# Expert stage of a transformer block written out: one weight load a tile, four up-projection banks, six homes for gathered rows

## The edit

The four-tile loops of all five engines become straight code over 43 tiles. Up weights, up biases, down weights and down bias of an expert are one array, and a tile takes one load of it into a ring of four; biases are read from there. A tile's load is issued right after the store of the tile four before it. The conversion and the split of the up weights take one instruction each, and so does the bias addition of the output rows. Gate and product halves of a chunk share a bank, four banks in turn, with one semaphore. Gathers read their indices from the slot table itself and have six homes; six are issued ahead, and the side work on GpSimd follows.

```diff
-            def load_first(t):
-                j, k, _, _ = t
-                rows = owner_rows(j)
-                if not (isinstance(j, int) and j < WEIGHT_RING):
-                    sp.wait_ge(e_wlo, CR * (j - 1))
-                    sp.sem_inc(wait_holder, 1)
-                sp.dma_start(e1_sb[k], expert1_rows[rows, :]).then_inc(e_w1[k], 16)
...
+            def load_weights(j):
+                rows = ds(sp.value_load(owner[0:1, j:j + 1], min_val=0, max_val=E - 1) * P, P)
+                sp.dma_start(ew_sb[j % WEIGHT_RING], expert_rows[rows, :]).then_inc(e_w[j % WEIGHT_RING], 16)
+
+            def store_rows(j):
+                sp.dma_start(slot_y_tiled[:, j * SUB:(j + 1) * SUB, :], ys_sb[:, j % 2, :, :]).then_inc(e_st[j % 2], 16)
...
-            with sp.Fori(0, TURNS) as i:
-                for n in range(WEIGHT_RING):
-                    load_first(expert_tile(i, n + WEIGHT_RING))
-                    store(expert_tile(i, n))
-                    load_second(expert_tile(i, n + WEIGHT_RING))
...
+            load_weights(0)
+            load_weights(1)
             sp.wait_ge(i_map, 1)
-            sp.wait_ge(e_x[0], 16 * SUB)
...
+            load_weights(2)
+            load_weights(3)
+            for j in range(EXPERT_TILES):
+                sp.wait_ge(e_yev, j + 1)
+                store_rows(j)
+                if j + WEIGHT_RING < EXPERT_TILES:
+                    load_weights(j + WEIGHT_RING)
...
-            def gather_rows(j, u):
-                pool.wait_ge(e_tr, j + 1)
-                nc.gpsimd.tensor_copy(idx_st[:, u, :], slot_token[:, ds(j * SUB, SUB)]).then_inc(e_idx, 1)
-                pool.wait_ge(e_idx, j + 1)
...
+            def gather_rows(j):
+                if j >= ROW_RING:
+                    pool.wait_ge(e_tr, j - ROW_RING + 1)
                 for s in range(SUB):
-                    nc.gpsimd.indirect_dma_start(xs_sb[:, u, s, :], None, xn_rows,
-                                                 bass.IndirectOffsetOnAxis(ap=idx_st[:, u, s:s + 1], axis=0)).then_inc(e_x[u], 16)
+                    nc.gpsimd.indirect_dma_start(xs_sb[j % ROW_RING][:, s, :], None, xn_rows,
+                                                 bass.IndirectOffsetOnAxis(ap=slot_token[:, j * SUB + s:j * SUB + s + 1], axis=0)
+                                                 ).then_inc(e_x[j % ROW_RING], 16)
...
+            for j in range(ROW_RING):
+                gather_rows(j)
+            pool.wait_ge(b_evac, B_ITEMS + RING)
+            for j in range(ROW_RING, EXPERT_TILES):
+                gather_rows(j)
+                if j - ROW_RING < SIDE_PAIRS:
+                    prepare(j - ROW_RING)
...
+            def weight_high(j):
+                k = j % WEIGHT_RING
+                act.wait_ge(e_w[k], 16 * (j // WEIGHT_RING) + 16)
+                nc.scalar.activation(e1_hi[:, j % 2, :], ew_sb[k][:, 0:2 * HR], ACT.Copy).then_inc(e_whi, 1)
...
+            rows_high(0)
+            for j in range(EXPERT_TILES):
+                if j + 1 < EXPERT_TILES:
+                    weight_high(j + 1)
+                expert_gate(j, 0)
+                if j + 1 < EXPERT_TILES:
+                    rows_high(j + 1)
+                expert_gate(j, 1)
+                expert_gate(j, 2)
...
+            def expert_act(j, c):
+                m = CR * j + c
+                dve.wait_ge(e_gate, m + 1)
+                nc.vector.scalar_tensor_tensor(eact[:, j % 2, c, :], bank[UP_BANKS[m % 4]][:, SLOTS:2 * SLOTS],
+                                               ew_sb[j % WEIGHT_RING][:, W_BIAS + c:W_BIAS + c + 1],
+                                               egate[:, m % 4, :], ALU.add, ALU.mult).then_inc(e_act, 1)
...
+            weight_low(0)
+            rows_low(0)
+            for j in range(EXPERT_TILES):
+                if j >= 2:
+                    expert_rows(j - 2)
+                if j + 1 < EXPERT_TILES:
+                    weight_low(j + 1)
+                expert_act(j, 0)
+                if j + 1 < EXPERT_TILES:
+                    rows_low(j + 1)
+                expert_act(j, 1)
+                expert_act(j, 2)
+            expert_rows(EXPERT_TILES - 2)
+            expert_rows(EXPERT_TILES - 1)
...
+            def expert_up(j, c):
+                m, u = CR * j + c, j % 2
                 if c == 0:
-                    pe.wait_ge(e_xlo, j + 1 + RING)
-                pe.wait_ge(e_wlo, m + 1 + RING * CR)
-                pe.wait_ge(e_gate, m + 1)
+                    pe.wait_ge(e_lo, 2 * j + 2)
+                if m >= 3:
+                    pe.wait_ge(e_act, m - 2)
...
+            for j in range(EXPERT_TILES):
+                for c in range(CR):
+                    expert_up(j, c)
+                    if c == 0 and j + 1 < EXPERT_TILES:
+                        slot_transposes(j + 1)
+                    if j:
+                        expert_down(j - 1, c)
```

More of the change, by code:

```diff
@@ L42 @@
 PAIRS = BATCH // 2
-E_PAIRS = EXPERT_TILES // 2
 CHUNK = 8
@@ L50 @@
 WEIGHT_RING = 4
-E_TURNS = (EXPERT_TILES - 2) // WEIGHT_RING
+ROW_RING = 6
+UP_BANKS = (4, 5, 6, 7)
 C_ID = 0
@@ L75, with block_kernel @@
 R_ALL = R_BS2 + D
-W1_ALL = 2 * HR + 2 * CR
-W2_ALL = CR * D + D
-def block_kernel(nc, x, w1, w2, ws1, ws2, expert1, expert2, wr, consts, bias_cols, bias_rows, out):
+W_BIAS = 2 * HR
+W_DOWN = W_BIAS + 2 * CR
+W_DBIAS = W_DOWN + CR * D
+W_ALL = W_DBIAS + D
+def block_kernel(nc, x, w1, w2, ws1, ws2, expert, wr, consts, bias_cols, bias_rows, out):
     fp32, fp32r, fp16 = mybir.dt.float32, mybir.dt.float32r, mybir.dt.float16
@@ L93, in block_kernel @@
     slot_y_tiled = slot_y.rearrange("(t p) d -> p t d", p=P)
-    expert1_rows = expert1.rearrange("e p h -> (e p) h")
-    expert2_rows = expert2.rearrange("e p h -> (e p) h")
+    expert_rows = expert.rearrange("e p h -> (e p) h")
     ctx = ExitStack()
@@ L156, in block_kernel @@
         slot = sb("slot", [P, TOP, TILES], u32)
-        ended = scratch[:, 2 * W1_ALL:2 * W1_ALL + EXPERT_TILES * E]
+        ended = scratch[:, ET:ET + EXPERT_TILES * E]
         owner_f = sb("owner_f", [P, EXPERT_TILES])
@@ L184, in block_kernel @@
         spare = sT[:, 1, :, :].rearrange("p t s -> p (t s)")
-        e1_sb = [scratch[:, 0:W1_ALL], scratch[:, W1_ALL:2 * W1_ALL], spare[:, 2 * W2_ALL:2 * W2_ALL + W1_ALL],
-                 cst[:, C_BEFORE:C_BEFORE + W1_ALL]]
+        w4_sb = sb("w4_sb", [P, W_ALL])
+        ew_sb = [scratch[:, 0:W_ALL], scratch[:, W_ALL:2 * W_ALL], spare[:, 0:W_ALL], w4_sb[:, :]]
         e1_hi, e1_lo = sb("e1_hi", [P, 2, 2 * HR], fp32r), sb("e1_lo", [P, 2, 2 * HR], fp32r)
[L188 to L192, removed]
+        xs_two = sb("xs_two", [P, 2, SUB, D])
+        xs_four = cst[:, C_BEFORE:C_BEFORE + 4 * SUB * D].rearrange("p (u s d) -> p u s d", u=4, s=SUB)
+        xs_sb = [xs_two[:, 0], xs_two[:, 1]] + [xs_four[:, u] for u in range(4)]
         xsT_hi, xsT_lo = sb("xsT_hi", [P, 2, SLOTS], fp32r), sb("xsT_lo", [P, 2, SLOTS], fp32r)
-        egate = gate_sb[:, :, 0:SLOTS]
+        egate = gate_sb[:, :, :].rearrange("p a (b s) -> p (a b) s", s=SLOTS)
         ys_sb = sb("ys_sb", [P, 2, SUB, D])
@@ L219, in block_kernel @@
         i_st, i_high, i_pool, i_mm, i_map = sems("i_st", "i_high", "i_pool", "i_mm", "i_map")
[L221 to L224, removed]
+        e_x = [sem(f"e_x{u}") for u in range(ROW_RING)]
+        e_st = sems("e_st0", "e_st1")
+        e_w = [sem(f"e_w{k}") for k in range(WEIGHT_RING)]
+        e_tr, e_xhi, e_whi, e_lo = sems("e_tr", "e_xhi", "e_whi", "e_lo")
+        e_up, e_gate, e_act, e_y, e_yev = sems("e_up", "e_gate", "e_act", "e_y", "e_yev")
         e_side, wait_holder = sems("e_side", "wait_holder")
@@ L237, in block_kernel @@
         B_ITEMS, D_ITEMS = 3 * BATCH, CS * BATCH
-        def expert_tile(i, n):
-            return WEIGHT_RING * i + n, n % WEIGHT_RING, i + n // WEIGHT_RING, WEIGHT_RING // 2 * i + n // 2
         ROOT_STEPS = 11
@@ L253, in _ @@
         def _(sp):
-            for s in e_st:
-                sp.sem_inc(s, 16)
             for q in range(4):
@@ L377, in _ @@
                     last.then_inc(i_pool, 1)
-            def gather_rows(j, u):
-                pool.wait_ge(e_tr, j + 1)
-                nc.gpsimd.tensor_copy(idx_st[:, u, :], slot_token[:, ds(j * SUB, SUB)]).then_inc(e_idx, 1)
-                pool.wait_ge(e_idx, j + 1)
-                pool.sem_inc(wait_holder, 1)
+            def gather_rows(j):
+                if j >= ROW_RING:
+                    pool.wait_ge(e_tr, j - ROW_RING + 1)
                 for s in range(SUB):
-                    nc.gpsimd.indirect_dma_start(xs_sb[:, u, s, :], None, xn_rows,
-                                                 bass.IndirectOffsetOnAxis(ap=idx_st[:, u, s:s + 1], axis=0)).then_inc(e_x[u], 16)
+                    nc.gpsimd.indirect_dma_start(xs_sb[j % ROW_RING][:, s, :], None, xn_rows,
+                                                 bass.IndirectOffsetOnAxis(ap=slot_token[:, j * SUB + s:j * SUB + s + 1], axis=0)
```

(167 more changed lines are left out.)

2 lines of the change are left out of this document (removed).

## What the kernel has to compute

```python
def _L0_ffn_ref(x, Ws1, bs1, Ws2, bs2, We1, be1, We2, be2, Wr, br):
    xf = x.reshape(-1, Dm)
    ys = _geglu(xf @ Ws1 + bs1) @ Ws2 + bs2          # shared expert
    logits = (xf @ Wr + br) / TAU
    top_val, top_idx = jax.lax.top_k(logits, 2)
    top_w = jax.nn.softmax(top_val, axis=-1)
    w = jnp.einsum('nke,nk->ne', jax.nn.one_hot(top_idx, E, dtype=x.dtype), top_w)
    h = jnp.einsum('nd,edh->enh', xf, We1) + be1[:, None, :]   # D=128 -> 2*HR=768
    act = _geglu(h)                                            # a * gelu(g)
    yE = jnp.einsum('enh,ehd->end', act, We2) + be2[:, None, :]
    return (ys + jnp.einsum('end,ne->nd', yE, w)).reshape(B, T, Dm)

xn = _layernorm(x)
x = x + attn(xn) + ffn(xn)     # attn: three two-layer MLPs for q, k, v, masked linear attention, layernorm
```

## The kernel as it stood

| | |
|---|---|
| time, 3 runs | 368.96 us (368.77 to 369.27) |
| span of the profiled execution | 410.2 us |
| busy share of the span: PE, DVE, ACT, POOL | 81%, 67%, 49%, 55% |
| TensorE, 110 to 250 us | granted clock 1.00, 17.7 to 19.2 us busy in each 20 us |
| DMA, 110 to 250 us | busy share 0.73 to 0.79, 208 to 223 GB/s |
| chain that ended last | PE 48%, issue 13%, DVE 11%, DMA gathering rows 8% |
| VectorE, mean of one: product L767, weight split L751, row split L757 | 481, 462, 417 ns |
| ScalarE, mean of one: gate L497, weight conversion L483 (a third of a tile's) | 473, 412 ns |
| loads of one tile's weights | 387.0 and 256.0 KB |
| store of one tile's output rows | 128.0 KB |

### Profiler output for the unedited kernel

One profiled execution on the slowest core, in us unless ns is written; L12 is line 12 of the kernel. 1 busy time (PEld: TensorE's weight loads), 2 busy tenths in 40 slices (PEclk: granted clock), 3 DMA queues, 4 the chain that ended last, 5 costly groups with the idle time before them and its releaser, 6 DMA issues.

```text
span 410.2 us, 9222 instructions
## 1 busy us (share of the span) xinstructions
PE 332.7 (81%) x2322; PEld 293.4 (72%) x2322; DVE 274.6 (67%) x823; ACT 202.4 (49%) x502; POOL 224.5 (55%) x271
## 2 busy tenths in 40 slices
PE   3899996886998899989989999889418777778753
PEld 3899674556898898988879889888317556666533
DVE  5941899715878778888878687775026544757456
ACT  1542675465556566565565565654027046055044
POOL 2753019967666766666766454503734455456610
PEclk9855899999999999999999999999958897998967
DMA  9821004006577778777777778962211131131301
GB/s 234 272 63 40 2 3 127 2 18 203 151 227 213 189 236 207 208 229 195 228 204 198 225 217 220 190 141 60 51 32 27 32 96 33 26 96 38 96 20 51
DMA packets 43441, 52.30 MB, mean 128 GB/s; under 512 B 5184, under 2 KB 29632, under 8 KB 43424
## 3 DMA queue, kind: packets, MB, share of 16 engines
q1 hardware_dynamic: 38624, 42.27, 35.6%
q0 software_dynamic: 4800, 9.84, 11.4%
HBM read 42.26 MB, written 9.83 MB: 127 GB/s over the span
## 4 chain that ended last, share of the span: by engine, by line
PE 48%; issue 13%; DVE 11%; DMA 9%; another core or an unknown queue 9%; POOL 5%; ACT 3%; POOLq 0%; DVEq 0%; ACTq 0%; SPq 0%
DMA xs_sb<-xn_rows,idx_st 8%; PE bank L935 8%; PE bank L933 8%; PE bank L1059 7%; PE bank L934 6%; PE bank L1100 3%; PE bank L1033 3%; PE bank L952 3%; PE bank L1110 3%; PE bank L1132 2%; POOL sT L375 2%; PE bank L939 2%; POOL xs_sb L386 1%; PE bank L962 1%
## 5 line engine op out<-in xcount | busy, mean ns | idle before, releaser
L386 POOL DMA_INDIRECT xs_sb<-xn_rows,idx_st x86 | 83.8, 975 | 47.1 <-POOL idx_st L382 28.5
L419 POOL DMA_INDIRECT scratch<-slot_y,slot x64 | 63.0, 985 | 61.0 <-DVE acc L848 29.0
L933 PE MATMUL bank<-xsT_hi,e_hi 128*128 128x256 f32 x258 | 83.9, 325 | 11.2 <-ACT gate_sb L497 6.0
L497 ACT ACTIVATE gate_sb<-bank,eb 128x256 f32<-128x256 f32 x129 | 61.0, 473 | 63.4 <-PE bank L935 53.6
L767 DVE SCALAR_TENSOR_TENSOR sT<-bank,eb,gate_sb 128x256 f32<-128x256 f32 x129 | 62.1, 481 | 33.3 <-ACT gate_sb L497 25.7
L935 PE MATMUL bank<-xsT_hi,e_lo 128*128 128x256 f32 x258 | 72.6, 281 | 0.0
L934 PE MATMUL bank<-xsT_lo,e_hi 128*128 128x256 f32 x258 | 72.5, 281 | 0.0
L933 PEld LDWEIGHTS bank<-xsT_hi,e_hi 128*128 128x128 f32 x258 | 48.8, 189 | 16.7 <-ACT gate_sb L497 10.6
L934 PEld LDWEIGHTS bank<-xsT_lo,e_hi 128*128 128x128 f32 x258 | 49.0, 190 | 0.0
L935 PEld LDWEIGHTS bank<-xsT_hi,e_lo 128*128 128x128 f32 x258 | 48.5, 188 | 0.0
L549 ACT ACTIVATE gate_sb<-bank,bcol 128x512 f32<-128x512 f32 x16 | 10.8, 680 | 70.9 <-remote 45.4
(11 more groups left out here) (153 smaller groups left out, 711.6 us busy)
## 6 DMA issues: line engine op xcount, KB each, us to landing
scratch<-in_expert SPq DMA_DIRECT2D x22, 387.0 KB
e_first<-in_expert SPq DMA_DIRECT2D x22, 256.0 KB
slot_y<-ys_sb SPq DMA_DIRECT2D x43, 128.0 KB
sT<-in_expert SPq DMA_DIRECT2D x21, 256.0 KB
sT<-in_expert SPq DMA_DIRECT2D x11, 387.0 KB
cst<-in_expert SPq DMA_DIRECT2D x10, 387.0 KB
x_all<-in_x SPq DMA_DIRECT2D x4, 512.0 KB, 5.3
xn_rows<-acc SPq DMA_DIRECT2D x4, 512.0 KB, 4.0
```

What stands on the lines that cost most here:

```text
L386: nc.gpsimd.indirect_dma_start(xs_sb[:, u, s, :], None, xn_rows, bass.IndirectOffsetOnAxis(ap=idx_st[:, u, s:s + 1], axis=0)).then_inc(e_x ...
L419: nc.gpsimd.indirect_dma_start(y_st[:, b % 2, k, t, :], None, slot_y, bass.IndirectOffsetOnAxis(ap=slot[:, k, b * TPB + t:b * TPB + t + 1] ...
L497: nc.scalar.activation(egate[:, g, :], bank[4 + g][:, 0:SLOTS], ACT.Gelu, bias=eb1[:, u, CR + c:CR + c + 1]).then_inc(e_gate, 1)
L933: mm(dst, w_high, x_high, start=True, stop=False)
```

## Timing with the edit

New time over old: 1.060, so slower.

The changed kernel takes 390.04 us (median of 4 runs, 388.57 to 392.28) against 368.87 us (364.76 to 369.27): ratio 1.060, 95% interval 1.053 to 1.067. It is slower by 21.2 us. The forecast was 378 us, +9 us, with a range from 356 to 393 us, so the time lies inside the range, near its slow end. Runs of one kernel fall into two groups some 5 us apart, at different mean granted clocks of TensorE: on one chip the kernel before took 363.1 to 364.3 us in three runs and 368.1 to 370.9 us in four.

A forecast was written before the change was run, and what follows sets the result against it. The prediction took a weight-load loop over two tiles, 4.65 us a tile against 4.2, as the bound: 17.5 us lost over 39 tiles, about 6 and 2 us given back, about +9 us, 378 us, between 356 and 393.

The forecast's parts named there:

- The loop, forecast at 4.65 us a tile: Expert tiles: store and load issue, landing, conversion, VectorE's low part and semaphores take 9.3 us for two tiles, 4.65 each.
- The pace before, taken as 4.2 us a tile: Expert tiles before the change: 4.2 us each; against 4.65 us, over 39 tiles, the change costs 17.5 us.
- About 6 us back at the opening and 2 us on the first four tiles: Start of the expert tiles: about 6 us given back at the opening gathers, 2 us on the first four tiles.
- The sum: Whole kernel: 17.5 us lost on 39 tiles, about 6 and 2 us given back; about +9 us, 378 us.
- The other side, TensorE's pace if a load landed in about 2 us: Expert tiles: TensorE sets 3.7 us a tile, 43 tiles save 21 us, kernel about 344 us; faster given 0.27.
- Two rivals: From the follow-ups, expert tiles: transfers fill the DMA engines (388 us or more), or code or banks slow engines (385 to 392).

## Afterwards

### Why the direction was right and the size was not

The main cause of the slower time is the lead of the weight load. With four buffers and one load a tile behind the store, the load of a tile starts when the output rows of the tile four earlier are made, and its conversion stands in ScalarE's order ahead of the gates of the tile before it. Output rows, store issue, load, conversion, products and output rows again form a loop over two tiles, 9.3 us long or 4.67 us a tile in the changed kernel's chain of waits, while TensorE needs 3.7 us. With the up weights loaded one tile earlier, all else as changed, the kernel took 360.2 us in place of 390.0. With a fifth weight buffer and the single load kept it took 365.2 us. The forecast had this loop; two other terms of its sum, the pace before and the time given back at the opening, were mis-sized, and both hid part of the loss.

**The loop, forecast at 4.65 us a tile.** Right, in mechanism and size; measured 4.67. In one turn of the chain, from 179.6 to 188.7 us, the load was issued 1.15 us after the output rows (forecast 1.4), landing took 4.20 (4.0), conversion 0.85 (0.8), VectorE's share, the low part, three products, the row split and the output rows, 2.8 (2.8), and the gaps between them 0.05 (0.3). On the landing, the Trainium skill, DMA: Bandwidth & Descriptors, section "Anatomy of one DMA", gives for GpSimd's path a fit of about 2.0 us plus the bytes at 436 GB/s; for 643 KB that makes an estimate of 3.5 us. These loads, from the sync engine and beside gathers and stores, landed in 4.0 to 4.3 us (medians), and the measurement decides.

**The pace before, taken as 4.2 us a tile.** Wrong, and the first term that was mis-sized. It was read from a profiled execution whose span was 410 us while the timed runs took 369 us, and the difference was not looked for in this stage. (It was worked out as 181.3 us over 43 tiles, from the gather of the third tile to the last gate; that trace's output rows, 42 steps in 176.8 us, happen to give 4.21 us as well.) A second trace of that kernel, with a span of 366.8 us, has 4.02 us; why the stage of the first took 7.6 us longer stays open. Over the last 39 tiles, those that the sum counted, output rows took 292.84 - 111.30 = 181.5 us in the changed kernel, 4.65 us a tile, and 272.65 - 117.27 = 155.4 us in that second trace, 3.98 us a tile. The loss there is 26.2 us, and not 17.5.

**About 6 us back at the opening and 2 us on the first four tiles.** Wrong, and the second term that was mis-sized: measured 0.7 and 0.5 us. The first output rows end 18.0 us after the slot table, against 18.7 before, and the fourth 12.9 us after the first, against 13.5. The 3.9 us read from the chain was the duration of a gather (the third tile's), not a wait of TensorE, which stood idle for 1.4 us there in the same trace and for 1.9 us in the second trace. And part of the gain was lost again: the first transposes come 7.9 us after the slot table against 6.0, since two weight loads now run beside the first gather. With those loads held until it landed the transposes came after 5.5 us, and the kernel still took 391.0 us, for the rest of the opening became no shorter. TensorE's clock took some of it as well: after standing idle for 2.3 us ahead of the first transposes it was granted 0.74 and 0.83 on the mean from 88 to 92 and from 92 to 96 us, between its levels of 1.2 and 2.4 GHz (0.50 and 1.00). The kernel before kept 1.00 there; in its second trace the clock fell later, to 0.73 from 100 to 104 us, after 1.9 us idle. In the kernel with the up weights loaded earlier TensorE stood idle for 1.0 us ahead of the first transposes, the clock stayed at 1.00, and the first output rows ended 16.2 us after the slot table.

```profile
88.00:92.00 4.00, 3.49 (x26) 3.31 (x27) 1.82 (x4) 1.93 (x4) 3.08 (x4) 0.74 0.19 51
92.00:96.00 4.00, 4.00 (x31) 4.00 (x30) 2.30 (x6) 2.43 (x6) 3.09 (x4) 0.83 0.17 49
```

These two lines are the changed kernel's (us, PE, PEld, DVE, ACT, POOL busy, granted clock, DMA share, GB/s).

**The sum.** Stage +26.2 - 0.5 - 0.7 = +24.9 us (rounded from 24.93), which is 212.5 against 187.6 us. These two traces had 80.3 and 85.1 us ahead of it, which takes back 4.7, and 0.5 us more behind: +20.7, against +21.2 in the timed medians. That they agree so closely is in part chance, since the part ahead of the slot table differs by 5 us between traces whatever the change; the change itself cost the stage 24.9 us. The forecast had +17.5 - 8, about +9.

**The other side, TensorE's pace if a load landed in about 2 us.** The pace itself was real: 3.69 us a tile between output rows with a fifth buffer, where nothing disturbed them. What failed was its condition, landing in 2 us; at about 4.2 us a loop over two tiles does not close within 3.7 us each. The waits of TensorE for gathered rows did vanish after the opening (9.8 us from 104 to 270 us in the second trace of the kernel before, none in the changed kernel), and they were paid for by longer waits for weights: ScalarE waited 87 us for them from 98 to 290 us (47.9 + 22.5 + 16.8).

Two rivals fell. The transfers were not the limit: DMA was busy 0.66 at 198 GB/s, and with the load earlier the same bytes ran at 257 GB/s. Nor was it the written-out code or the shared banks: the two kernels that took 360.2 and 365.2 us keep both. The Trainium skill, Perfetto Trace Analysis, section "Optimization Strategy", says that the same gap repeating on the engine that should be saturated can mean there is no room for the next tile to be allocated. The trace agrees in part: TensorE's repeated wait for the row split behind the weights, 32.9 us in 26 waits, fell to 4.4 us in 2 with a fifth buffer, but with four buffers and the up weights loaded earlier it fell to 3.7 us as well.

### What to carry to other kernels

When loads are merged or moved behind another wait, follow the new load from its release to its first use and back to the event that released it: the length of that loop, divided by the tiles it spans, is a floor on the pace, whatever the DMA share says (here 4.67 us a tile at a share of 0.66). Merging two loads whose buffers come free at different times gives both the later of the two starts and the earlier of the two deadlines; a further buffer took 30.1 us out of the stage here, and splitting them again, with the first part issued as soon as its buffer was free, 34.0 us. Take the pace of the kernel before from a trace whose span fits the timed runs, and read a transfer in a chain as its duration, not as what an engine loses (3.9 us against 1.4 us here).

### What had not been expected of the hardware

The part ahead of the slot table, the same work in both kernels, took 80 to 81 us in three traces and 85 us in four. The time lies in TensorE's granted clock. Busy time by window (us, PE, PEld, DVE, ACT, POOL, granted clock, DMA share, GB/s), first of the changed kernel (80.3 us), then of the second trace of the kernel before (85.1 us):

```profile
18.00:22.00 4.00, 3.92 (x48) 3.83 (x47) 3.68 (x16) 3.31 (x7) 3.12 (x3) 1.00 0.46 129
...
26.00:30.00 4.00, 4.00 (x26) 3.94 (x25) 1.57 (x6) 1.08 (x2) 1.77 (x2) 0.50 0.46 131
```

```profile
18.00:22.00 4.00, 4.00 (x26) 3.94 (x26) 3.68 (x16) 1.84 (x4) 3.12 (x3) 0.50 0.30 84
...
26.00:30.00 4.00, 4.00 (x27) 3.94 (x27) 0.00 (x0) 1.84 (x4) 1.42 (x3) 0.50 0.00 0
```

0.50 is 1.2 of 2.4 GHz; from 18 to 22 us 26 matmuls went through and not 48. In the second trace of the kernel before TensorE stood idle for 1.50 us ahead of its transposes at 15.6 us, and the clock fell; in the changed kernel's it stood idle for 0.80 us there, the clock kept 1.00 and fell only later, with 1.67 us idle ahead of the transposes at 25.7 us. The other five traces go the same way: idle for 1.4 to 1.5 us there and 85 us, or for 0.5 to 1.0 us and 80 to 81 us. Idle time alone does not decide it: ahead of the third tile's transposes the first trace of the kernel before was idle for 1.4 us and kept 1.00. What does was not tried, and no kernel was traced both ways; but variants of the changed kernel that leave this part alone lie on both sides, so a difference of 5 us between two traces can come from a part that no change touched.
